# ViT block on Trainium2: the image's columns laid side by side for the attention tables

### What does this kernel compute?

```python
def _rel_indices(n, max_rel):
    m = n - 1
    side = int(m ** 0.5)
    r = np.arange(m)
    dv = r[None, :] // side - r[:, None] // side
    dh = r[None, :] % side - r[:, None] % side
    iv = np.clip(dv, -max_rel, max_rel) + max_rel + 1
    ih = np.clip(dh, -max_rel, max_rel) + max_rel + 1
    iv = np.pad(iv, ((1, 0), (1, 0)))
    ih = np.pad(ih, ((1, 0), (1, 0)))
...
attn = jnp.einsum('bhqd,bhkd->bhqk', q, k) * scale
r_p_k = tab_kv[iv] + tab_kh[ih]
attn = attn + jnp.einsum('bhqd,qkd->bhqk', q, r_p_k) * scale
attn = jax.nn.softmax(attn, axis=-1)
out = jnp.einsum('bhqk,bhkd->bhqd', attn, v)
r_p_v = tab_vv[iv] + tab_vh[ih]
out = out + jnp.einsum('bhqk,qkd->bhqd', attn, r_p_v)
out = out.transpose(0, 2, 1, 3).reshape(b, n, QKV_DIM)
return out @ proj_w.T + proj_b
```

### What does the change do?

`xP` holds a second copy of x with the tokens of a grid column side by side, written by ScalarE out of the same PSUM bank as the first copy; it overlays the rows of the group in `hin`, which the transposes have used by then, so the next rows are loaded later (step 88 instead of 56). The column sums are loaded to a buffer `ap_in`, and GpSimd copies them into `ap` in the order of the columns. The fetches of one group's sums are at least two steps apart. The class-row products of side 0 and side 1 of the bias are merged into one by adding their weights once, and side 1's class column is filled with zeros. The values' jobs and what follows them start two steps later.

```diff
@@ group_rows
+    xP = arena[0:LO, 4 * GT:4 * GT + GROUP * 2 * ROWS * SIDE].rearrange("p (i f g j) -> p i f g j", i=GROUP, f=2, g=SIDE)
-    hin = arena[:, 4 * GT:4 * GT + CHUNKS * D].rearrange("p (c n) -> p c n", c=CHUNKS)
+    hin = arena[:, 4 * GT + 48:4 * GT + 48 + CHUNKS * D].rearrange("p (c n) -> p c n", c=CHUNKS)
@@ attention_weights, VectorE
-                    for side in range(2):
-                        v.tensor_copy(w[f"tz_{hs}{f}"][:, side], w[f"tw_{hs}{f}"][:, side, 0:1, :]
-                                      .broadcast_to([m, SLOT, HG])).then_inc(tk_done, 1)
+                    class_row, other = (w[f"tw_{hs}{f}"][:, side, 0:1, :].broadcast_to([m, SLOT, HG]) for side in range(2))
+                    v.tensor_tensor(w[f"tz_{hs}{f}"], class_row, other, ALU.add).then_inc(tk_done, 1)
@@ attention
+    ap_in = take(2 * NT)[0:HG * SLOT].rearrange("p (t n) -> p t n", t=2)
+    def columns(a, q):
+
+        return a[:, :, 1 + ROWS * q:1 + ROWS * (q + 1)]
-    VB_AT, OUT_AT, IN_AT, KB_AT = 8, 39, 47, 56
+    VB_AT, OUT_AT, IN_AT, KB_AT = 10, 41, 49, 58
+    def sums_at(j):
+        return max(H1 * j + 17, j // GROUP * NH + 40 + 2 * (j % GROUP))
@@ attention, SyncE
                 after(sp, vb_psum, JOBS * g)
+                after(sp, ap_ok, j)
                 r = 4 * g * HG * SLOT
-                sp.dma_start(ap[:, :, cols], sum_rows[r:r + 4 * HG * SLOT, cols].rearrange("(t p) n -> p t n", t=4)
-                             ).then_inc(ap_loaded, 16)
+                for side, to, loaded in ((0, ap[:, 0:2, cols], ap_loaded), (1, ap_in, cols_loaded)):
+                    rows = sum_rows[r + 2 * side * HG * SLOT:r + 2 * (side + 1) * HG * SLOT, cols]
+                    sp.dma_start(to, rows.rearrange("(t p) n -> p t n", t=2)).then_inc(loaded, 16)
@@ rows_in
-                sp.wait_ge(xT_psum, GROUP * g)
+                sp.wait_ge(kb_psum, JOBS * g)
@@ the steps of SyncE
-                    if t == max(H1 * j + 17, j // GROUP * NH + 40):
+                    if t == sums_at(j):
-                if t - g * NH == IN_AT + 9 and g + 2 < NG:
+                if t - g * NH == 88 and g + 2 < NG:
@@ x_bias, TensorE
-                               tokens(x, side, [q])[:, 0], start=(a == 0), stop=(a == 1), skip_group_check=True)
-                if last:
+                               xP[:, :, a, q] if side else tokens(x, 0, [q])[:, 0],
+                               start=(a == 0), stop=(a == 1), skip_group_check=True)
+                if last and side == 0:
-                        t = mm(out[:, k * n:k * n + GROUP], w[f"tz_{hs}{a}"][:, side], x[:, :, 0],
+                        t = mm(out[:, k * n:k * n + GROUP], w[f"tz_{hs}{a}"], x[:, :, 0],
@@ x_values, TensorE
+                    pe.wait_ge(ap_ok, GROUP * (g + 1))
-                    mm(o, w["pv_a"][:, side * (ROWS + 1) + n - 1 - q, a:a + m], tokens(at_, side, [q])[:, 0],
+                    sums_a, sums_b = (columns(s, q) if side else tokens(s, 0, [q])[:, 0] for s in (at_, bt))
+                    mm(o, w["pv_a"][:, side * (ROWS + 1) + n - 1 - q, a:a + m], sums_a,
-                    t = mm(o, w["pv_b"][:, side * (ROWS + 1) + n - 1 - q, a:a + m], tokens(bt, side, [q])[:, 0],
+                    t = mm(o, w["pv_b"][:, side * (ROWS + 1) + n - 1 - q, a:a + m], sums_b,
@@ take_xT, ScalarE
+                cp(xTs[g % 2][0:LO, :, i * NT:(i + 1) * NT], x)
+
+                cp(xP[:, i], x[:, :, 1:].rearrange("p f (j g) -> p f g j", g=SIDE)).then_inc(xT_ok, 1)
@@ take_bias, ScalarE
-                    ins = cp(dst[:, :, 0], psum[0:m, bank, n:n + GROUP])
+                    ins = cp(dst[:, :, 0], w["zeros"][0:m] if side else psum[0:m, bank, n:n + GROUP])
@@ GpSimd
+            def sort_sums(j):
+
+                pool.wait_ge(cols_loaded, 16 * (j + 1))
+                if j % GROUP == 0:
+                    after(pool, vb_psum, JOBS * (j // GROUP))
+                c = j % GROUP * NT
+                nc.gpsimd.tensor_copy(ap[:, 2:4, c], ap_in[:, :, 0])
+                nc.gpsimd.tensor_copy(ap[:, 2:4, c + 1:c + NT].rearrange("p t (g j) -> p t g j", g=SIDE),
+                                      ap_in[:, :, 1:].rearrange("p t (j g) -> p t g j", g=SIDE)).then_inc(ap_ok, 1)
@@ the steps of GpSimd
+                for j in range(max(0, (k - NH) // H1 - 1), min(nimg, k // H1 + 1)):
+                    if k == sums_at(j) + 3:
+                        sort_sums(j)
+            for j in range(nimg):
+                if sums_at(j) + 3 >= TOTAL:
+                    sort_sums(j)
```

More of the change, by code:

```diff
@@ L45 @@
 RF = 6
-ARENA = 28632
+ARENA = 29000
 def counts(n):
@@ L297, in group_rows @@
     xTs = [arena[0:HI + 1, 2 * GT * r:2 * GT * (r + 1)].rearrange("p (f n) -> p f n", f=2) for r in range(2)]
-    hin = arena[:, 4 * GT:4 * GT + CHUNKS * D].rearrange("p (c n) -> p c n", c=CHUNKS)
-    return xTs, hin
+    xP = arena[0:LO, 4 * GT:4 * GT + GROUP * 2 * ROWS * SIDE].rearrange("p (i f g j) -> p i f g j", i=GROUP, f=2, g=SIDE)
+    hin = arena[:, 4 * GT + 48:4 * GT + 48 + CHUNKS * D].rearrange("p (c n) -> p c n", c=CHUNKS)
+    return xTs, xP, hin
 def weight_sources(arena):
@@ L349, in attention_weights @@
     wq_d, proj_d, tabk, tabv, t0, pv_sb, g1row = weight_sources(arena)
-    xTs, hin = group_rows(arena)
+    xTs, xP, hin = group_rows(arena)
     with nc.Block() as block:
@@ L406, in _ @@
             v.memset(w["eps"], EPS).then_inc(built, 1)
+            v.memset(w["zeros"], 0.0).then_inc(built, 1)
             dve.wait_ge(tk_psum, 1)
@@ L417, in _ @@
                 for hs in "ab":
-                    for side in range(2):
-                        v.tensor_copy(w[f"tz_{hs}{f}"][:, side], w[f"tw_{hs}{f}"][:, side, 0:1, :]
-                                      .broadcast_to([m, SLOT, HG])).then_inc(tk_done, 1)
-            dve.wait_ge(tk_done, 16)
-            dve.wait_ge(built, 7)
+                    class_row, other = (w[f"tw_{hs}{f}"][:, side, 0:1, :].broadcast_to([m, SLOT, HG]) for side in range(2))
+                    v.tensor_tensor(w[f"tz_{hs}{f}"], class_row, other, ALU.add).then_inc(tk_done, 1)
+            dve.wait_ge(tk_done, 12)
+            dve.wait_ge(built, 8)
 def attention(nc, ctx, io, w, arena, psum, pv_rows, hA, h_in, h2, kb_rows, sum_rows, router_d, nimg):
@@ L441, in attention @@
     pT_psum, pT_ok, o_psum, o_ok, a_ok = (sem(n) for n in ("pT_psum", "pT_ok", "o_psum", "o_ok", "a_ok"))
-    a_moved_a, a_moved_b, ap_loaded = sem("a_moved_a"), sem("a_moved_b"), sem("ap_loaded")
+    a_moved_a, a_moved_b, ap_loaded, ap_ok = sem("a_moved_a"), sem("a_moved_b"), sem("ap_loaded"), sem("ap_ok")
+    cols_loaded = sem("cols_loaded")
     y_psum, y_ok, vb_psum, vb_ok, hT_psum, h2_ok = (sem(n) for n in ("y_psum", "y_ok", "vb_psum", "vb_ok", "hT_psum", "h2_ok"))
@@ L452, in take @@
         return a
-    xTs, hin = group_rows(arena)
-    off[0] = 4 * GT + CHUNKS * D
+    xTs, xP, hin = group_rows(arena)
+    off[0] = 4 * GT + 48 + CHUNKS * D
     hres = take(CHUNKS * D).rearrange("p (c n) -> p c n", c=CHUNKS)
@@ L853, in take_xT @@
                 act.wait_ge(xT_psum, GROUP * g + i + 1)
-                cp(xTs[g % 2][0:LO, :, i * NT:(i + 1) * NT],
-                   psum[0:LO, x_bank("in", g, i), 0:2 * NT].rearrange("p (f n) -> p f n", f=2)).then_inc(xT_ok, 1)
+                x = psum[0:LO, x_bank("in", g, i), 0:2 * NT].rearrange("p (f n) -> p f n", f=2)
+                cp(xTs[g % 2][0:LO, :, i * NT:(i + 1) * NT], x)
+                cp(xP[:, i], x[:, :, 1:].rearrange("p f (j g) -> p f g j", g=SIDE)).then_inc(xT_ok, 1)
             def take_bias(g, j):
@@ L1093, in _ @@
                     residual(g - 1, n)
-                n = at(t, g, 49, 2, GROUP)
+                n = at(t, g, 51, 2, GROUP)
                 if n is not None and g:
                     h2_statistics(g - 1, n)
-                n = at(t, g, 50, 2, GROUP)
+                n = at(t, g, 52, 2, GROUP)
                 if n is not None and g:
                     h2_moment(g - 1, n)
-                n = at(t, g, 51, 2, GROUP)
+                n = at(t, g, 53, 2, GROUP)
                 if n is not None and g:
@@ L1837, in kept @@
     w["eps"] = sb("eps", CHUNKS)[:]
+    w["zeros"] = sb("zeros", GROUP)[:]
     w["wr"] = sb("wr", D)[:]
@@ L1846, in kept @@
             n = f"tz_{hs}{f}"
-            w[n] = sb(n, 2 * HG * SLOT)[0:m].rearrange("p (s i h) -> p s i h", s=2, h=HG)
+            w[n] = sb(n, HG * SLOT)[0:m].rearrange("p (i h) -> p i h", h=HG)
     w["pv_a"] = sb("pv_a", (ROWS + SIDE + 2) * D)[0:HG * SLOT].rearrange("p (g n) -> p g n", n=D)
```

### What did one profiled run look like?

The page is one execution under the profiler, slowest core; times in us unless marked ns, Lnnn a source line. Parts: engine busy times, 40 slices in busy tenths (PEclk is TensorE's granted clock), DMA queues, the critical chain, the costliest instruction groups (busy, mean ns, idle before and its releaser), DMA issues. The chain is left out here.

```text
span 4669.4 us, 86393 instructions
## 1 busy us (share of the span) xinstructions
PE 4492.3 (96%) x30956; PEld 4346.0 (93%) x30956; DVE 2608.9 (56%) x7195; ACT 1708.7 (37%) x5603; POOL 1078.7 (23%) x1429
## 2 busy tenths in 40 slices
PE   6979999999999999999999999999769999999999
PEld 6969999999999999999999999998759999999999
DVE  3117656757666665675675666657534444444444
ACT  0013433333334344344333333433124444444443
POOL 0002222222222222222222222212112222223222
PEclk9979999999999999999999999999879999999999
DMA  7723211211111121121121111111111101111010
GB/s 216 223 70 68 45 35 27 45 34 36 32 42 41 24 46 33 23 53 35 27 45 35 35 35 34 36 25 29 35 43 28 28 28 29 32 28 28 28 28 22
DMA packets 242834, 208.72 MB, mean 45 GB/s; under 512 B 52677, under 2 KB 228602, under 8 KB 242049
## 3 DMA queue, kind: packets, MB, share of 16 engines
q1 hardware_dynamic: 223634, 187.01, 16.7%
q10 hardware_dynamic: 17740, 11.93, 0.8%
q0 software_dynamic: 1056, 4.45, 0.4%
HBM read 134.94 MB, written 68.36 MB: 44 GB/s over the span
## 5 line engine op out<-in xcount | busy, mean ns | idle before, releaser
L943 POOL TENSOR_TENSOR arena<-arena 98x392 f32<-98x392 f32 x768 | 645.7, 841 | 2295.3 <-DVE arena L995 2295.3
L878 ACT ACTIVATE arena<-banks,arena 98x196 f32<-98x196 f32 x1536 | 637.9, 420 | 1176.2 <-DVE arena L990 1174.1
L763 PE MATMUL banks<-sb_kx,arena 96*98 96x196 f32 x3072 | 645.1, 332 | 8.0 <-DVE sb_kx L986 6.1
L793 PE MATMUL banks<-arena,sb_vx 98*96 98x196 f32 x3072 | 642.4, 332 | 0.4 <-ACT arena L887 0.4
L990 DVE TENSOR_REDUCE arena<-banks 98x2 f32<-98x392 f32 x768 | 430.7, 561 | 334.2 <-PE banks L763 322.1
L763 PEld LDWEIGHTS banks<-sb_kx,arena 96*98 96x98 f32 x3072 | 471.8, 166 | 18.5 <-DVE sb_kx L986 7.0
L793 PEld LDWEIGHTS banks<-arena,sb_vx 98*96 98x96 f32 x3072 | 445.0, 165 | 6.0 <-issue 0.5
L1000 DVE COPY arena<-banks 98x392 f32<-98x392 f32 x768 | 425.8, 554 | 4.7 <-PE banks L772 3.9
L983 DVE COPY arena<-banks 64x196 f32<-64x196 f32 x384 | 135.9, 354 | 503.4 <-PE banks L747 503.4
L772 PE MATMUL banks<-sb_ident,arena 98*98 98x98 f32 x3072 | 389.7, 249 | 11.5 <-DVE arena L1000 6.6
L746 PE MATMUL banks<-arena,sb_qkv_lo 96*128 96x196 f32 x1536 | 385.0, 331 | 0.5 <-ACT arena L866 0.5
(11 more groups left out here) (235 smaller groups left out, 8208.3 us busy)
## 6 DMA issues: line engine op xcount, KB each, us to landing
arena<-in_xI SPq DMA_DIRECT2D x72, 384.0 KB, 4.7
bias_rows<-arena SPq DMA_DIRECT2D x32, 588.0 KB, 4.2
arena<-bias_rows SPq DMA_DIRECT2D x256, 73.5 KB, 2.7
sum_rows<-arena SPq DMA_DIRECT2D x256, 73.5 KB, 2.5
arena<-sum_rows SPq DMA_DIRECT2D x64, 294.0 KB, 4.0
arena<-h_attended SPq DMA_DIRECT2D x128, 147.0 KB
arena<-h_by_class SPq DMA_DIRECT2D x224, 72.0 KB
h_attended<-arena SPq DMA_DIRECT2D x64, 147.0 KB
```

The lines of the kernel that those rows point to most:

```text
L763: t = mm(psum[0:TC, L0 + k % 2, c * NT:(c + 1) * NT], qx[0:KQ, h, c * TC:(c + 1) * TC], kx[0:KQ, h, :], start=True, stop=True)
L793: t = mm(psum[0:KQ, bank_of(pair_use(u)), (k % 2) * NT:(k % 2 + 1) * NT], vx[0:TC, kc, k % H1, :], pT[0:TC, k % 2, kc, :], start=(kc == 0) ...
L878: e = nc.scalar.activation(prob[0:TC, k % 3, c, :], psum[0:TC, L0 + k % 2, c * NT:(c + 1) * NT], ACT.Exp, bias=nmax[0:TC, k % 3, c:c + 1], ...
L943: tt(pr, pr, prec[0:TC, k % 3].rearrange("p (c o) -> p c o", o=1).broadcast_to([TC, 2, NT]), ALU.mult).then_inc(prob_ok, 1)
```

### What were the times without the change?

| | |
|---|---|
| median of three runs | 4676.91 us |
| the profiled execution's own time | 4671.19 us |
| its span | 4669.4 us |
| mean granted TensorE clock | 0.976 |
| TensorE matmuls busy | 4492.3 us (96%) |
| VectorE, ScalarE, GpSimd busy | 56%, 37%, 23% |

### What was predicted before the run?

TensorE was taken to bound the kernel where the change acts. The terms summed as 4677 - 178 - 5 + 4 + 26 + 5 = 4529 us; the prediction was 4528 us, range 4498 to 4565.

### Faster or slower?

Change in run time: -3.0%.

| | before | after |
|---|---|---|
| median, measured together | 4676.63 us (4672.11 to 4679.08) | 4538.14 us (4531.86 to 4541.41) |
| ratio, 95% interval | | 0.9703 (0.9687 to 0.972) |
| span of the profiled execution | 4669.4 us | 4539.6 us |
| TensorE matmuls busy | 4492.3 us | 4322.8 us |
| granted TensorE clock | 0.976 | 0.975 |

The kernel is 138.5 us faster by the medians and 129.8 us by the two profiles.

What follows compares the result with a forecast made beforehand.

Steps and rivals of the forecast that it cites:

- TensorE bounds the attention stage, so that what it saves leaves the time: Between 1200 and 2000 us TensorE is busy 793.34 of 800 us; time it saves there leaves the total.
- The stride costs, not the data; 832 products save 0.214 us each, 178 us: Table products over columns, read 13 elements apart, start 0.42 us apart; side by side they should save 178 us.
- Every other class-row job goes, 5 us: Class-row products: 16 jobs of four instructions, about 0.3 us each, go, saving 5 us.
- The second copy of x costs up to 4 us ahead of the loop: ScalarE's added copy of x is hidden except in group 0, ahead of the loop: up to 4 us.
- SyncE waits for GpSimd's sort before it can fetch more sums: Step 44 of each group: SyncE's wait makes step 48's bias load about 3.3 us late, 26 us over eight groups.
- The last sort and a nearly full VectorE, 5 us: The last sort, and VectorE nearly full in the steps of the column values, may cost another 5 us.
- The rival forecast: Column products: 0.42 us not from stride; 5 us won against 35 us of waits, 4707 us; chance of slower 0.03.

Runs made afterwards that it cites:

- the keys' part alone: Changed kernel with the values' path as before (one fetch, no sort, products 13 elements apart), keeping second copy of x, contiguous key products, merged class rows: 4569.5 us.

### Why was the prediction right, and where its sizes were off?

The prediction was 4528 us with a range of 4498 to 4565; 4538.14 us were measured, 138.5 us less than before. **The cause of the gain is the distance between the elements that TensorE reads as moving data.** With the column products reading 13 elements apart again and all else as changed, the kernel took 4715.84 us, 177.7 us more.

- *TensorE bounds the attention stage, so that what it saves leaves the time:* right. It was busy 793 of 800 us there, and by the profiles of the run above and of the changed kernel 174.4 us came back, where the products themselves took 171.2 us more.
- *The stride costs, not the data; 832 products save 0.214 us each, 178 us:* right, and the size nearly so. From start to start of the instructions these products took 348.5 us before and 178.0 us after, 170.5 us less, 0.205 us each. (The busy time of their groups falls by 178.1 us, but counts overlaps twice.) In a kernel that reads at distances of 1 to 8 elements, a product takes 0.205, 0.23, 0.31 and 0.42 us at 1, 2, 3 and 4 elements and 0.436 us on the mean of 5 to 8; up to 13 it stays at 0.41 to 0.44. The Trainium skill's page "Advanced Engine Details and Errata", section "SBUF Cachelines", has lines of 16 bytes, of which each needs at least two accesses to hide the latency. Four float32 elements are 16 bytes, and the trace agrees: 0.42 us from the distance on at which each element has a line to itself, and 0.23 us, 12% above the packed 0.205, where two share one.
- *Every other class-row job goes, 5 us:* right: 5.4 us, from 9.9 to 4.5 us from start to start.
- *The second copy of x costs up to 4 us ahead of the loop:* right. TensorE's products of the keys in the first group start at 319.35 instead of 315.61 us, 3.7 us later. Its eight waits for the copies, 0.95 instead of 0.57 us each, make 3.1 us of that; the other 0.7 us had come before the first copy.
- *SyncE waits for GpSimd's sort before it can fetch more sums, and so the bias load for step 48 of each group, the first head of its fifth image, comes 3.3 us late, 26 us in all:* the mechanism is right, and this is the term that was most mis-sized. TensorE waited 39.1 us in all, 4.5 to 5.9 us a group. In the first group the logits waited from 503.9 to 508.37 us, 3.35 us after the bias load at 505.02, which stood behind a store of sums, and that behind a fetch that had to wait for a sort. What the sum left out is TensorE's clock: it fell to 0.50 during the wait, and the next 3.8 us of work ran at that level too: the work from 508.37 to 512.85 us took 4.48 us, where at full clock it takes 2.34. That is 2.1 us here; over the eight groups 41.6 us of work behind the waits ran at that level, which costs about 21 us. So the term is about 60 us instead of 26. With the fetches four steps apart instead of two, and nothing else, the kernel took 4472.26 us, 65.9 us less, and the logits waited 0.2 us in all. By the profiles that was 69.2 us: 38.8 us less idle time of TensorE and 30.4 us less busy time for the same instructions, 23.3 of them in the attention loop, where the clock had been low for 61.4 us and now was for 3.4. Some 5 us lie in the feed-forward part, where the clock was also low for less time, for a reason that was not tried.
- *The last sort and a nearly full VectorE, 5 us:* absent. The wait for the last sort is 3.0 us, where the fetch had cost 2.6 us before. TensorE's waits on VectorE in the attention loop became shorter by 5.7 us, mostly at the logits, where 6.1 us of them are gone, while those on GpSimd's scaling grew from 3.8 to 6.4 us.
- *What the sum left out on the side of the gain:* the strided products had brought the clock down too, for the work behind them. In the kernel before, the clock was low eight times in the attention loop right behind a job of strided products, with TensorE busy throughout; in the changed kernel this is gone. TensorE's other work in the loop took 2458.0 us before and 2442.2 us with packed products and no waits, 15.8 us less. So the gain from the packed reads is larger than the 170.5 us of the products, and the low clock behind the new waits took it back: in the changed kernel the other work takes 2465.5 us.

Taken together for the two profiles: -170.5 (products) - 5.4 (class rows) + 6.7 (the rest of TensorE's work, by the clock: what the waits cost, less what the strided products had cost) + 39.7 (idle time of TensorE: 216.8 after 177.1 us) = -129.5 us, against -129.8 us measured. Of the idle time 37.2 us are the waits at step 48 (39.1 less the 1.9 of before) and 3.1 us the copies of x; the rest, longer and shorter waits, comes to nearly nothing. The medians differ by 138.5 us: the profiled run of before (4671.19 us) was 5.4 us quicker than its median, that of the changed kernel (4541.41 us) 3.3 us slower. So the gain forecast, 149 us, was 10 us too high. The products gave 7 us less, the waits cost 11 us more, and the clock cost 7 us net that were in no term; the 5 us for the last sort and VectorE did not come, and the 9 us between profiles and medians go the same way. That the median lies so close to the forecast is in part luck: the clock was left out on the side of the cost and on the side of the gain, and most of it cancelled.

With the keys' part alone the kernel took 4569.5 us. So the sorted values, whose products take 84 us less from start to start, were worth only 31 us as they were scheduled. The rival forecast, that 0.42 us is the price of 120 columns for another reason, fell with the 0.20 us of the contiguous ones.

### What carries over to other kernels?

Lay out float32 moving data so that neighbours are read one after another: on this TensorE a product of 120 columns took 12% longer at a distance of two elements, 50% longer at three and twice as long from four on, and one strided copy by an engine with time to spare (0.48 us on ScalarE, 0.86 us on GpSimd for 390 elements) replaces many strided reads. A queue issues in program order, so that a wait for a single buffer holds up everything behind it; look for the most urgent transfer there, and put the fetch that must wait behind it. A wait of TensorE that lasts 4.5 us also costs the clock behind it; here that added about half of the wait. Read a forecast's terms one by one even when the total comes out: here the clock was missing on both sides.

### What did the runs show of the hardware?

At the low clock a strided product is no slower. In the kernel before, the keys' products of the first group ran partly at 0.50. Timeline of before, products over columns and what came next:

```profile
329.78 11.09 PE L687 MATMUL banks<-arena,sb_tw_a 96*96 96x120 f32 x52
...
341.22 11.15 PE L687 MATMUL banks<-arena,sb_tw_b 96*96 96x120 f32 x52
...
355.45 0.86 PE L747 MATMUL banks<-arena,sb_qkv_hi 97*128 97x196 f32 x2
...
363.31 0.50 PE L747 MATMUL banks<-arena,sb_qkv_hi 97*128 97x196 f32 x2
```

Windows of before, the second of these rows:

```profile
341.00:352.00 11.00, 11.00 (x55) 11.00 (x55) 0.00 (x0) 2.82 (x6) 0.00 (x0) 0.50 0.18 55
```

At a clock of 0.50 an instruction took 11.15 / 52 = 0.214 us, half of the 0.42 us of a product at full clock, that is about as much as there (0.21). Packed products do slow down: 0.86 against 0.50 us in the last two rows. So the strided reads are bound by something that does not follow TensorE's clock.

The clock also fell without any wait. In the attention loop of the kernel before it was low ten times: eight times right behind a job of strided products with TensorE busy throughout, and twice behind a wait. With the keys' part of the change alone that came seven times, in the changed kernel and in the one with spaced fetches never. For one of the eight, strided products of the values ran from 1959.66 us on to 1962.98, and the clock went down with their last (windows before and behind):

```profile
1955.00:1962.00 7.00, 7.00 (x48) 6.62 (x46) 5.57 (x16) 2.73 (x11) 1.29 (x2) 1.00 0.00 0
1962.80:1966.20 3.40, 3.40 (x15) 3.01 (x14) 1.13 (x2) 0.92 (x4) 0.33 (x1) 0.55 0.26 42
```

In the first group of the changed kernel, the packed products at the same place ran at full clock:

```profile
334.00:340.40 6.40, 6.40 (x67) 6.40 (x66) 0.00 (x0) 3.05 (x6) 0.00 (x0) 1.00 0.32 97
```

With those products reading at a distance again and the rest of the change in place, the clock there is back at 0.50:

```profile
341.00:347.00 6.00, 6.00 (x31) 6.00 (x30) 0.00 (x0) 1.42 (x4) 0.00 (x0) 0.50 0.34 100
```

In the attention loop of this kernel nine such falls behind strided products are back, where the changed kernel, which differs in nothing but the reads, has none. So the strided reads bring the clock down; by what way was not isolated.
